# A three-layer graph network on one core: the order of sign making in layer 1, and of column loads and sum areas around the last blocks

**Profile.** One profiled execution on the slowest core, in us unless ns is written; L12 is line 12 of the kernel. 1 busy time (PEld: TensorE's weight loads), 2 busy tenths in 40 slices (PEclk: granted clock), 3 DMA queues, 4 the chain that ended last, 5 costly groups with the idle time before them and its releaser, 6 DMA issues. The chain is left out here.

```text
span 2220.5 us, 31742 instructions
## 1 busy us (share of the span) xinstructions
PE 1894.8 (85%) x9263; PEld 1356.9 (61%) x9297; DVE 1766.8 (80%) x4900; ACT 1557.8 (70%) x3187; POOL 980.7 (44%) x1003
## 2 busy tenths in 40 slices
PE   1289999999869998888969999978888989999874
PEld 0167778778757777777858888854444444444343
DVE  7868889888758888888869999977777777777732
ACT  0045555555547878888859999968888888888854
POOL 0267777777734433444256666602222222222256
PEclk9989999999979999999989999989999999999998
DMA  1188888878756767767667777749999999999983
GB/s 32 51 327 280 275 282 287 283 269 292 264 187 205 237 230 236 238 229 238 216 203 233 230 234 232 230 178 393 418 415 417 413 414 411 405 417 407 401 306 127
DMA packets 213327, 618.42 MB, mean 278 GB/s; under 512 B 31652, under 2 KB 91413, under 8 KB 212772
## 3 DMA queue, kind: packets, MB, share of 16 engines
q1 hardware_dynamic: 166116, 490.78, 60.0%
q0 software_dynamic: 47040, 125.62, 16.8%
HBM read 335.59 MB, written 283.58 MB: 279 GB/s over the span
## 5 line engine op out<-in xcount | busy, mean ns | idle before, releaser
L461 POOL DMA_INDIRECT fresh<-agg_rows,gat_pos x392 | 397.9, 1015 | 441.9 <-issue 303.0
L711 PE MATMUL v_ps<-x_high,w_high 128*128 128x512 f32 x1176 | 484.9, 412 | 2.0 <-DVE x_low L1035 2.0
L1284 PE MATMUL sum_ps<-xb,ident 128*128 128x512 f32 (+1 forms) x784 | 411.5, 607 | 64.1 <-ACT xb L1381 38.8
L713 PE MATMUL v_ps<-x_high,w_low 128*128 128x512 f32 x1176 | 464.9, 395 | 0.0
L712 PE MATMUL v_ps<-x_low,w_high 128*128 128x512 f32 x1176 | 464.6, 395 | 0.0
L1047 DVE TENSOR_TENSOR_SCAN top<-mask,top,v_ps 128x512 f32<-128x512 bf16 x294 | 376.0, 1280 | 96.0 <-PE v_ps L713 86.2
L1381 ACT ACTIVATE xb<-sum_ps,shiftb,rstdb 128x256 f32<-128x256 f32 (+1 forms) x784 | 371.9, 569 | 60.0 <-DVE shiftb L1357 60.0
L1263 POOL DMA_INDIRECT out_dram<-slot,put_src x168 | 165.7, 987 | 550.9 <-SPq L1207 268.4
L1343 DVE BATCH_NORM_STATS2 bstatsb<-sum_ps 128x6 f32<-128x256 f32 (+1 forms) x784 | 272.0, 415 | 5.2 <-remote 2.6
L1284 PEld LDWEIGHTS sum_ps<-xb,ident 128*128 128x128 f32 (+1 forms) x784 | 139.8, 190 | 219.8 <-issue 103.6
L1035 DVE TENSOR_TENSOR x_low<-x_full,x_high 128x1024 fp32r<-128x1024 f32 x196 | 238.8, 1218 | 23.9 <-ACT x_high L553 20.5
(11 more groups left out here) (198 smaller groups left out, 2866.4 us busy)
## 6 DMA issues: line engine op xcount, KB each, us to landing
xb<-in_x_dram SPq DMA_DIRECT2D x130, 768.0 KB, 10.4
out_dram<-xb SPq DMA_DIRECT2D x130, 768.0 KB, 10.5
agg_cols<-agg SPq DMA_DIRECT2D x147, 512.0 KB, 3.5
agg_rows<-rows SPq DMA_DIRECT2D x98, 512.0 KB, 5.4
own<-agg_cols SPq DMA_DIRECT2D x98, 512.0 KB, 5.3
own_rows<-own SPq DMA_DIRECT2D x49, 512.0 KB, 7.5
own_f<-agg_cols SPq DMA_DIRECT2D x49, 512.0 KB, 10.0
slot<-own_rows SPq DMA_DIRECT2D x42, 512.0 KB, 10.7
```

Of the source, the lines that this page charges most:

```text
L461: nc.gpsimd.indirect_dma_start(to[:, g % FILLS, j, :], None, from_[:, :], bass.IndirectOffsetOnAxis(ap=places[:, t:t + 1], axis=0)).then_i ...
L711: nc.tensor.matmul(to[:, :], w_high[:, s, k, out_m], x_high[:, b, s, k, :], start=(start and k == 0), stop=False)
L713: ins = nc.tensor.matmul(to[:, :], w_low[:, s, k, out_m], x_high[:, b, s, k, :], start=False, stop=((one and s == 1 or not one and s == 0) ...
L1284: nc.tensor.matmul(to, ident[0:np_, 0:np_], xb[0:np_, n % NX, q:q + 2, :].rearrange("p r d -> p (r d)"), start=True, stop=False)
```

**Starting point.**

- time, median of 3 runs: 2222.25 us (2216.97 to 2234.72)
- the profiled execution: its own time, its span: 2222.37 us, 2220.5 us
- mean granted TensorE clock: 0.968
- TensorE (PE) busy: 1894.8 us, 85%
- VectorE (DVE) busy: 1766.8 us, 80%
- ScalarE (ACT) busy: 1557.8 us, 70%
- GpSimd (POOL) busy: 980.7 us, 44%
- moved by DMA: 618.42 MB, mean 278 GB/s

**Task.**

```python
# x (100000, 256) f32; src, dst (25000,) i32; thetas, phis (3, 256, 256); gammas, betas (3, 256)
def gnn(x, src, dst, thetas, phis, gammas, betas):
    N = x.shape[0]
    for l in range(3):
        xi = x[src]
        xj = x[dst]
        e = relu((xj - xi) @ thetas[l].T + xi @ phis[l].T)
        agg = segment_max(e, src, num_segments=N)
        agg = where(agg < -1e+30, 0.0, agg)
        mu = agg.mean(axis=0)
        var = agg.var(axis=0)
        x = relu((agg - mu) * rsqrt(var + 1e-5) * gammas[l] + betas[l])
    return x

out = layernorm(x + gnn(x, src, dst, thetas, phis, gammas, betas), axis=-1)
```

**Patch.** In layer 1 the call of `sides` in an odd step goes ahead of the call of `columns`. In layers 1 and 2 the load of own columns is issued four groups ahead instead of three, once the buffer's last reader is done. In the last stage the 34 groups are spread over the first 128 of the 131 blocks; the columns of the first three late groups are loaded beside blocks 123, 125 and 129, where before the first was loaded beside block 127 and the other two behind the blocks; the first two are activated after blocks 129 and 130, where before both were after block 130; and the first late group is summed in the area that the blocks don't use, the second in the area of the second last block, the third in that of the last.

```diff
@@ layers 1 and 2, DMA queue of SyncE
                         if not one:
-                            if g + FILLS < NG:
-                                sp.wait_ge(i_full[layer], g + 1)
-                                load_own(g + FILLS)
+                            for ahead in ([FILLS, FILLS + 1] if g == 0 else [g + FILLS + 1]):
+                                if ahead < NG:
+                                    sp.wait_ge(i_full[layer], ahead - FILLS + 1)
+                                    load_own(ahead)
@@ layers 1 and 2, ScalarE
                         for g in range(NG):
+
+                            if layer == 1 and g % 2 and IN_1 + (g + 1) // 2 < NG:
+                                sides(IN_1 + (g + 1) // 2)
                             if g + 2 < NG:
                                 columns(g + 2)
-                            if layer == 1 and g % 2 and IN_1 + (g + 1) // 2 < NG:
-                                sides(IN_1 + (g + 1) // 2)
@@ last stage
-            after_block = [(g + 1) * (last_block + 1) // SLOTS - 1 for g in range(SLOTS)]
+            after_block = [(g + 1) * (last_block - 2) // SLOTS - 1 for g in range(SLOTS)]
...
-            loads_after, acts_after = [[[g for g in range(SLOTS + 1) if (after_block + [last_block + 2])[g] - ahead == n] for n in range(-ahead, last_block + 1)]
+            loads_after, acts_after = [[[g for g in range(SLOTS) if after_block[g] - ahead == n] for n in range(-ahead, last_block + 1)]
                                        for ahead in (5, 2)]
...
             def sum_of(g):
 
-                return [fin_ps, *(ps[:, 0:G, :] for ps in sum_ps)][(g - SLOTS + 1) % 3 if g >= SLOTS else 0]
+                areas = [fin_ps, sum_ps[1 - last_block % 2][:, 0:G, :], sum_ps[last_block % 2][:, 0:G, :]]
+                return areas[(g - SLOTS) % 3 if g >= SLOTS else 0]
@@ last stage, DMA queue of SyncE
                         load_groups(n)
-                    for g in (SLOTS + 1, SLOTS + 2):
-                        load_cols(g)
+
+                        for g, beside in ((SLOTS, last_block - 7), (SLOTS + 1, last_block - 5), (SLOTS + 2, last_block - 1)):
+                            if n == beside:
+                                load_cols(g)
@@ last stage, TensorE
-                        if SLOTS <= g < SLOTS + 2:
-                            pe.wait_ge(y_b, PAIRS * (last_block + 1))
-                        if g >= SLOTS + 2:
+                        if SLOTS < g <= SLOTS + 2:
+                            pe.wait_ge(y_b, PAIRS * (last_block + g - SLOTS - 1))
+                        if g > SLOTS + 2:
                             pe.wait_ge(y_f, g - 2)
-                        elif 0 < g < SLOTS:
+                        elif 0 < g <= SLOTS:
                             pe.wait_ge(y_f, g)
@@ last stage, ScalarE
                         activate_ahead(n)
-                    activate(SLOTS + 1)
+                        if last_block - 2 < n:
+                            activate(SLOTS + n - last_block + 1)
```

**Outcome.** Faster: a run takes 2.7% less time than it did.

The changed kernel takes 2166.07 us (median, 2163.42 to 2167.62) against 2227.47 us (2216.97 to 2234.72) for the kernel before in the same series. The ratio is 0.9727, with a 95% interval of 0.968 to 0.9773.

A forecast was written before the change was run, and what follows sets the result against it. The prediction took layer 1 to be bound by TensorE. From 2222 us it took 38 us for the waits, 1 us for the clock and 4 us for the last stage: about 2179 us, range 2164 to 2196.

The forecast's parts named there:

- The waits: Layer 1: TensorE's whole wait for the signs goes, since ScalarE makes them in its idle time; 38 us off the path.
- the delay that the prediction named as its danger: Layer 1: signs wait for their late broadcast load, holding up every second step's columns over 2 us; about 2235 us.
- The clock: Layer 1: a shorter gap on TensorE may also spare some of the lowered clock; counted as 1 us.
- Own columns asked for earlier: Layer 1: asking for own columns a group earlier changes nothing, since no wait there names them.
- The last stage: End of kernel: first late group follows the last block directly, perhaps 8 to 11 us earlier; 4 us kept.
- the loads moved among the blocks: Last stage: about 1 MB of columns moves into blocks whose transfers already fill the DMA engines; costs 2.5 us.

**Why the prediction was nearly right, and where its terms were off.**

**The main cause.** The kernel became faster because ScalarE makes the signs of layer 1's lookups before the columns of a later group instead of after them. TensorE, which bounds layer 1, had waited for the signs 21 times, 2.0 us each, 41.8 us in all. With this edit alone the kernel took 2169.34 us, against 2230.21 us on the same chip and 2166.07 us for the whole change in its own series; layer 1 fell from 486.3 to 436.0 us, and to 435.8 us with the whole change.

**The waits: right, a little too small.** The prediction took the whole wait off the path, because the signs would fit into time in which ScalarE idles anyway, and counted 37.9 us. In the trace after, the signs take 0.71 us and ScalarE still waits 0.26 us for the turned tile behind them, so they cost nothing; the delay that the prediction named as its danger, signs that wait for their own load, did not come. But the 37.9 us came from a stretch that left out two of the 21 waits (and were 37.9 of its 47.6 us of idle time, which is less than nearly all). The whole is 41.8 us in the list of waits. In the starts of the lookups it is a little more: two steps took 18.78 us with the wait, where the clock did not fall, and 16.66 us after the change, so each wait cost 2.12 us, and 21 of them 44.5 us.

**The clock: the term that was mis-sized.** The prediction said that a shorter gap may also spare some of the lowered clock, and counted 1 us. In the trace before the clock fell in 4 of the pairs of steps, which then took some 20.4 us instead of 18.8: about 6 us, which with the 44.5 us of the waits comes to the 50.5 us by which layer 1 became shorter. In the medians the clock cost about 15 us, an estimate: with each wait filled by 16 products that nobody reads, so that TensorE never idled there, the kernel took 2211.14 us instead of 2230.21 us, and some 4 us of these 19.1 are lookups that began 0.18 us sooner. No stretch of 20 us from 674 to 1094 us then showed a granted clock under 1.00. The prediction had the evidence in sight: it quoted a mean granted clock of 0.95 for its stretch of layer 1. Part of that is the slow beginning of the layer, 0.64 in its first 40 us, which the change leaves as it is (0.62); behind it the clock was 0.98, and in the trace after it is 1.00. It should have asked how much time at the lower clock lies behind the waits, instead of setting down 1 us. That number differs from run to run: the clock fell 4 times in one trace and 11 times, ten of them in a row, in another of the same layer 1, which took 486.3 and 497.8 us. This fits the spread of the runs: 2219.81 to 2242.6 us in 19 runs of the kernel before, the fastest at a mean granted clock of 0.973 and the slowest at 0.958, against 2210.08 to 2212.8 us in four runs with filled waits, at 0.972 to 0.974. The Trainium skill, page "TensorE: Matmul & The Clock Gate", section "HAM oscillation — how this bites in real kernels", describes a matmul kernel whose waits between bursts of products put the array back to the lower clock, so that each burst starts slow. The traces here agree in part. The waits are shorter than the 3 to 5 us of that kernel, and yet the clock fell behind some of them, but not behind all; and it fell about 1.5 us after the wait, not at its end: products at starts 0.43 us apart from 799.05 us on, the level of 1.2 GHz, behind a wait that ended at 797.54 us, and 0.23 us apart elsewhere, that of 2.4 GHz.

**Own columns asked for earlier: right.** The prediction gave this part nothing, since no engine's wait named those loads. Alone it measured a ratio of 0.9996 (0.9972 to 1.002).

**The last stage: the right sum from two wrong sizes.** The prediction let the first late group (the first of the 15 groups of rows that follow the last block) start 8 to 11 us earlier, took off 2.5 us for the loads moved among the blocks, and kept 4 us. The last stage did get 4.8 us shorter in the traces, which was luck: the last block ended 4.6 us later, counted from the start of the stage, and the first late group reached GpSimd only 2.5 us earlier. The step that failed is that this group can follow the last block directly, because its columns are there. They had been loaded, but ScalarE still had to scale them, and in its order that work stood behind the second last block: it ended at 2063.92 us, and TensorE, idle for 4.06 us, began at 2064.02 us. The group's rows had landed at 2060.91 us, after a store of 12.61 us that had to free their buffer, so they did not hold it last. This is read from the trace; no run moved that work of ScalarE. The other half of the gain is a break of 2.90 us in GpSimd's issues behind that group, which is gone: from there to the end GpSimd now puts out 60 tiles, one every 1.29 us, with no break over 0.53 us. With the edits of this stage alone the ratio was 0.9978 (0.9951 to 1.0005), which does not by itself show a gain; the stage's times in the traces, 738.8 and 742.1 us with the edits against 743.6 to 747.2 us without, are the evidence. That GpSimd's issues bound the end is read from the trace and was not tried.

**The sum.** 39 us were forecast for layer 1 and 50.5 came in the traces; 4 us for the last stage and 4.8 came. That is how 2179 us were forecast and 2166 us measured: the forecast set out from the 2222 us of the profiled execution, which was among the shorter ones of the kernel before (median 2227.47 us in the series of the result).

**What to carry to other kernels.**

When the engine that bounds a stage waits for a small result of another engine, look whether that engine idles just before the larger work it does first: putting the small result there costs nothing. Add up such a wait over the whole stage and not over a convenient stretch of it. Where TensorE is the bound and its granted clock is below 1.00 in that stage but not in a like one without the wait, price the clock too, over all steps; filling the wait with needless products is a quick experiment that tells the two apart, if the filling is as long as the wait. And data that has been loaded is not yet ready if another engine must still work on it: look where that work stands in the engine's order.

**What the runs showed of the hardware.**

TensorE idled for 2.0 us in each second step and was busy for some 16.8 us between these gaps. Its clock fell behind some of the gaps and not behind others: behind 4 of 21 in one trace, behind 11 in another, ten of them in a row, with the same program and the same waits. Each stretch of 20 us with a lowered clock did 95 or 96 instructions where 100 to 110 were usual, and two steps took some 20.4 us instead of 18.8 us. With the gaps filled the clock did not fall in those steps, and the kernel became 19.1 us faster, of which some 4 us have another cause; its four runs lay within 3 us, where 19 runs with the gaps spread over 23 us.
